# Patch embedding moved from a stage of its own into the scan layers, as eight products of 96 rows per group

## The edit

The stage and `proj` go. The images of a group are loaded by rows: partition (half, channel, row of the patch), 2 x 48 = 96 rows, the second half shifted by eight pixels, so that one product with a step of 16 elements takes two pixel columns of every patch. Eight products of 429 columns make the embedding; two further rows in the first one carry the bias and the position term. They go into `y_ps` in slots 3 and 4 of the second run of each round of the previous group (the call of `run` with `emb` set), and ScalarE copies the result into one of four `h0` tiles in slot 5. That tile serves the final sum too. The sums into `y_ps` move to slots 6, 7 and slot 1 of the next run, and `hc` gets eight buffers.

```diff
-        embed_patches(nc, x, tok_W, tok_b, tok_pos_emb, identity_ready, ident, proj_dram, dma["proj_stored"])
...
+        def load_images(sp, g):
+            i = g % 2
+            for half in range(2):
+                e0 = HALF_E * half
+                for c in range(CH):
+                    r0 = ROWS * half + PSZ * c
+                    for k in range(G):
+                        sp.dma_start(xg[i][r0:r0 + PSZ, k, :, 0:PH * PSZ - e0],
+                                     x[first_of(g) + k, c, :, e0:].rearrange("(w q) j -> q w j", q=PSZ)).then_inc(x_in[i], 16)
...
             def _(sp):
+                load_images(sp, 0)
                 for dst, src in loads:
                     sp.dma_start(dst, src).then_inc(loaded, 16)
+                sp.wait_ge(ones_made, 3)
+                sp.dma_start(w_tok[2 * ROWS + 1:2 * ROWS + 2, 0, :],
+                             prm["b_tok"].rearrange("(o d) -> o d", o=1)).then_inc(ones_in, 16)
+                for i in range(2):
+                    for k in range(G):
+                        sp.dma_start(
+                            xg[i][2 * ROWS:2 * ROWS + 1, k, :, :].rearrange("p w (j e) -> p (w j) e", e=PSZ)[:, :, 0:1],
+                            prm["pos"][0:1, 1:, :], allow_slow_non_contiguous=True).then_inc(ones_in, 16)
+                load_images(sp, 1)
...
+        def embed(pe, g, es):
+            pe.wait_ge(x_in[g % 2], every_image * (g // 2 + 1))
+            for e in es:
+                k = 2 * ROWS + 2 if e == 0 else 2 * ROWS
+                ins = pe.matmul(y_ps[:, 0:PATCHES], w_tok[0:k, e, :],
+                                xg[g % 2][0:k, :, :, :].rearrange("p g w (j e) -> p (g w j) e", e=PSZ)[:, :, e],
+                                start=(e == 0), stop=(e == HALF_E - 1))
+            if es[-1] == HALF_E - 1:
+                ins.then_inc(embedded, 1)
+
+        def take_embedded(act, g):
+            act.wait_ge(embedded, g + 1)
+            at_least(act, dec_mm, g - 3)
+            nc.scalar.activation(patches_of(h0[g % 4]), y_ps[:, 0:PATCHES].rearrange("d (g p) -> d g p", g=G),
+                                 ACT.Copy).then_inc(emb_read, 1)
+
-        def begin_y(pe, l, s):
+        def begin_y(pe, l, s, parts):
             at_least(pe, gelu_made, s)
+            pe.wait_ge(emb_read, parts)
...
             for i in (j, j + 1):
                 for k in range(2):
                     r, q = quarter(i, k)
-                    ins = pe.matmul(y_ps[32 * r:32 * (r + 1), 0:T], gather[:, q, :], hc[i % RING][:, k, :], start=False,
+                    ins = pe.matmul(y_ps[32 * r:32 * (r + 1), 0:T], gather[:, q, :], hc[i][:, k, :], start=False,
...
-            at_least(pool, summed, c - RING + 1)
-            nc.gpsimd.tensor_tensor(hc[r][:, :, :], h[r][:, :, :],
+            at_least(pool, summed, c - PAIRS + 1)
+            nc.gpsimd.tensor_tensor(hc[j][:, :, :], h[r][:, :, :],
...
             def round_of(i, taken, ahead):
-                run((0, 2 * i - 1, i), (1, 2 * i - 2, i - 2), (1, 2 * i, i - 1), taken)
+                run((0, 2 * i - 1, i), (1, 2 * i - 2, i - 2), (1, 2 * i, i - 1), taken,
+                    i + 1 if i + 1 < n else None)
...
         @block.sync
         def _(sp):
-            def load(g):
-                at_least(sp, h0c_mm, g)
-                for k in range(G):
-                    sp.dma_start(patches_of(h0, k), patches_from(g, k)).then_inc(h0_in, 16)
-
-            def again(g):
-                at_least(sp, dec_mm, g)
-                for k in range(G):
-                    sp.dma_start(patches_of(h0_again, k), patches_from(g, k)).then_inc(again_in, 16)
+            def images(g):
+                sp.wait_ge(embedded, g - 1)
+                load_images(sp, g)
...
+                if g + 4 < ngroup:
+                    images(g + 4)
                 store(g)
...
-                    if pairs is not None and j % 2 == 0:
-                        if j >= LAG_Y:
-                            if j == LAG_Y:
-                                begin_y(pe, pairs[0], pairs[1])
-                            sum_two(pe, pairs[1], j - LAG_Y)
-                        elif post is not None:
-                            sum_two(pe, post[1], PAIRS - LAG_Y + j)
+                    if pairs is not None and j == 6:
+                        begin_y(pe, pairs[0], pairs[1], parts_before_y(pairs))
+                        sum_two(pe, pairs[1], 0)
+                    if pairs is not None and j == 7:
+                        sum_two(pe, pairs[1], 4)
+                    if post is not None and j == 1:
+                        sum_two(pe, post[1], 6)
...
+                    if pairs is not None and j == 6:
+                        sum_two(pe, pairs[1], 2)
+                    if emb and j in (3, 4):
+                        if j == 3 and post is not None:
+                            pe.wait_ge(gelu_made, post[1] + 1)
+                        embed(pe, emb, range(HALF_E // 2 * (j - 3), HALF_E // 2 * (j - 2)))
```

More of the change, by code:

```diff
@@ L49, in wait_apart @@
     eng.wait_ge(sem, value)
[L53 to L214, removed]
-            def step(t, par, before):
-                for blk, nph in enumerate(NBLK):
-                    n = t * NB + blk
-                    at_least(act, acc_done, n - 1)
-                    for k in range(1, KC, 2):
-                        act.wait_ge(turned, n * KC + k + 1)
-                        nc.scalar.activation(pix[blk % 2][:, k, 0:nph * P], tp[:, (blk * KC + k) % 4, 0:nph * P],
-                                             ACT.Copy).then_inc(pix_odd, 1)
-                    if blk:
-                        take_product(n - 1, t, blk - 1, par, before)
-                    elif not isinstance(t, int) or t:
-                        take_product(n - 1, t - 1, NB - 1, 1 - par, None)
-            steps(act, step)
-            take_product(PW * NB - 1, PW - 1, NB - 1, (PW - 1) % 2, None)
-        @block.gpsimd
-        def _(pool):
-            def step(t, par, before):
-                pool.wait_ge(acc_copied, (t + 1) * NB)
-                pool.dma_start(out[t], res[par][:, :, :].rearrange("p b h -> p (b h)")).then_inc(stored[par], 16)
-            steps(pool, step)
-            pool.wait_ge(stored[0], 16 * (PW // 2 + 1))
-            pool.wait_ge(stored[1], 16 * (PW // 2))
@@ L249 @@
 RING = 4
-LAG_H, LAG_Y = 1, 4
+LAG_H = 1
+ROWS = CH * PSZ
+HALF_E = PSZ // 2
+PATCHES = G * NPATCH
 AT = dict(center=(0, None), var0=(1, None), dt=(4, 0), dt_sum=(5, 2), b=(6, 1), c=(7, 4), gelu=(2, 2), mix=(3, 3),
@@ L255, with ssm_layers @@
 EXP_LN_SET = "natural_log_exp_and_others"
-def ssm_layers(nc, prm, ident, proj_dram, h1_dram, ngroup=NGROUP):
+def ssm_layers(nc, prm, ident, x, h1_dram, ngroup=NGROUP):
     with ExitStack() as ctx:
@@ L290, in ssm_layers @@
         b_dec, cls0, cls1, pos0 = (cols[:, 10 + i:11 + i] for i in range(4))
-        h0 = sb("h0", [D, G, L])
-        h0_again = sb("h0_again", [D, G, L])
+        xg = [sb(f"xg{i}", [2 * ROWS + 2, G, PW, PH * PSZ]) for i in range(2)]
+        w_rows = sb("w_rows", [D, CH * PSZ * PSZ])
+        w_order = sb("w_order", [D, HALF_E, 2 * ROWS])
+        w_tok = sb("w_tok", [2 * ROWS + 2, HALF_E, D])
+        h0 = [sb(f"h0_{i}", [D, G, L]) for i in range(4)]
         h0c = sb("h0c", [D, T])
@@ L312, in ssm_layers @@
         h = [sb(f"h_ring{i}", [P, 2, T]) for i in range(RING)]
-        hc = [sb(f"hc{i}", [P, 2, T]) for i in range(RING)]
+        hc = [sb(f"hc{i}", [P, 2, T]) for i in range(PAIRS)]
         dx_ps = [ps(f"dx_ps{i}", [P, 1024]) for i in range(2)]
@@ L320, in ssm_layers @@
         loaded, s_pool, s_act, s_pe, s_dve = (sem(n) for n in ("loaded", "s_pool", "s_act", "s_pe", "s_dve"))
+        w_in, w_ordered, w_turned, w_made, ones_made, ones_in = (sem(n) for n in (
+            "w_in", "w_ordered", "w_turned", "w_made", "ones_made", "ones_in"))
+        x_in = [sem(f"x_in{i}") for i in range(2)]
+        first_of = lambda g: min(G * g, B - G)
+        def load_images(sp, g):
[7 more added lines that the diff above has]
+                                     x[first_of(g) + k, c, :, e0:].rearrange("(w q) j -> q w j", q=PSZ)).then_inc(x_in[i], 16)
+        every_image = 16 * 2 * CH * G
         with nc.Block() as block:
@@ L365, in _ @@
             def _(act):
+                act.dma_start(w_rows[:, :], prm["W_tok"]).then_inc(w_in, 16)
                 for dst, src in strided:
@@ L372, in _ @@
             def _(pe):
+                for e in range(HALF_E):
+                    pe.wait_ge(w_ordered, e + 1)
+                    ins = pe.transpose(dx_ps[0][0:2 * ROWS, e * D:(e + 1) * D], w_order[:, e, :], ident[:, :])
+                ins.then_inc(w_turned, 1)
                 pe.wait_ge(loaded, every)
@@ L388, in _ @@
             def _(dve):
+                nc.vector.memset(w_tok[2 * ROWS:2 * ROWS + 2, 0, :], 1.0).then_inc(ones_made, 1)
+                for i in range(2):
+                    nc.vector.memset(xg[i][2 * ROWS:2 * ROWS + 2, :, :, :].rearrange(
```

(102 more changed lines are left out.)

## The program it belongs to

```python
x: (128, 3, 176, 208)                      # patches of 16 x 16 pixels, 11 x 13 of them
patches = x.reshape(B, C, PW, P1, PH, P2).transpose(0, 2, 4, 3, 5, 1).reshape(B, PW * PH, P1 * P2 * C)
proj = einsum('bnp,dp->bnd', patches, W) + b           # 768 -> 128
h = concat([cls, proj]) + pos_emb; h = concat([cls_tok, h])
z = layernorm(h)
for i in range(2):                                     # scan layers
    A = -exp(A_log[i]); Bm = z @ W_B[i] + b_B[i]; Cm = z @ W_C[i] + b_C[i]
    dt = softplus(z @ W_dt[i] + b_dt[i])
    hs = scan over l of  hs = exp(dt * A) * hs + (dt * z) * Bm     # 128 x 16 states
    y = gelu(sum_n Cm * hs + D_skip[i] * z) @ W_mix[i] + b_mix[i]
    z = z + layernorm(y) * ln_g[i] + ln_b[i]
h = h + z @ W_dec + b_dec
h = h + ffn(layernorm(h))                              # attention, routing to 8 experts
```

## Where the time went without the edit

| | |
|---|---|
| median of 3 runs | 4023.2 us (4018.01 to 4031.05) |
| the profiled execution | 4027.07 us, span 4025.4 us, mean granted clock 0.948 |
| TensorE busy | 3591.3 us (89%) |
| VectorE busy | 2922.8 us (73%) |
| ScalarE busy | 2536.8 us (63%) |
| GpSimd busy | 2173.0 us (54%) |

### One profiled run, no edit

How to read it: one execution, slowest core, us unless ns; L and a number is a source line. 1 busy time by engine, 2 the same in 40 slices (tenths; PEclk the granted TensorE clock), 3 DMA queues, 4 the chain that set the end, 5 groups by cost and what they waited for, 6 DMA issues and landing times. The chain is left out here.

```text
span 4025.4 us, 82509 instructions
## 1 busy us (share of the span) xinstructions
PE 3591.3 (89%) x29335; PEld 1826.9 (45%) x29335; DVE 2922.8 (73%) x4131; ACT 2536.8 (63%) x4741; POOL 2173.0 (54%) x1574
## 2 busy tenths in 40 slices
PE   6995899999999999999999994799999999995998
PEld 4662233333332333333333331466666666664998
DVE  4543899999999999999999993244544444434665
ACT  2432778887787888887878872355555555542554
POOL 0002678888877888888788872023333333323444
PEclk9996999999999999999999995799999999977999
DMA  6531111111111111111111102111111111112332
GB/s 272 235 144 21 10 14 14 14 14 14 14 19 15 15 14 14 14 14 14 14 15 18 15 10 58 34 32 37 44 43 38 38 38 37 33 29 64 94 93 74
DMA packets 480129, 175.39 MB, mean 44 GB/s; under 512 B 403118, under 2 KB 464849, under 8 KB 475504
## 3 DMA queue, kind: packets, MB, share of 16 engines
q1 hardware_dynamic: 458976, 127.30, 15.0%
q0 software_dynamic: 14128, 38.06, 2.6%
q10 hardware_dynamic: 6624, 4.75, 0.4%
HBM read 120.32 MB, written 52.16 MB: 43 GB/s over the span
## 5 line engine op out<-in xcount | busy, mean ns | idle before, releaser
L504 POOL TENSOR_TENSOR hc<-h_ring,c_st 128x870 f32<-128x870 f32 x688 | 1286.3, 1877 | 395.6 <-DVE h_ring L496 323.3
L496 DVE TENSOR_TENSOR_SCAN h_ring<-a,dx_ps 128x870 f32<-128x870 f32 x688 | 1352.8, 1966 | 23.5
L481 ACT ACTIVATE a<-dt_ps,a_neg 128x432 f32<-128x432 f32 x1376 | 778.8, 618 | 159.4 <-PE dt_ps L440 150.2
L440 PE MATMUL dt_ps<-dt,spread 32*128 32x435 f32 x2752 | 831.8, 583 | 0.6 <-POOL dt L564 0.4
L440 PE MATMUL dx_ps<-dtx,spread 32*128 32x435 f32 x2752 | 694.0, 581 | 116.7 <-DVE h_ring L496 116.1
L489 DVE TENSOR_TENSOR dx_ps<-dx_ps,b_st 128x870 f32<-128x870 f32 x688 | 720.6, 1047 | 90.3 <-PE dx_ps L440 88.9
L1272 DVE TENSOR_REDUCE mx<-s_ps 128x4 f32<-128x580 f32 x320 | 243.8, 763 | 514.6 <-PE s_ps L1241 513.4
L440 PEld LDWEIGHTS dx_ps<-dtx,spread 32*128 32x128 f32 x2752 | 208.3, 185 | 587.5 <-DVE h_ring L496 383.1
L1347 POOL TENSOR_TENSOR oT<-o_sb,rec 128x290 f32<-128x290 f32 x128 | 99.8, 802 | 469.0 <-ACT rec L1339 469.0
L471 PE MATMUL y_ps<-hc,gather 128*32 128x435 f32 x2752 | 330.7, 553 | 16.3 <-POOL hc L504 16.3
L440 PEld LDWEIGHTS dt_ps<-dt,spread 32*128 32x128 f32 x2752 | 290.9, 185 | 101.5 <-ACT a L481 97.3
(11 more groups left out here) (289 smaller groups left out, 5925.1 us busy)
## 6 DMA issues: line engine op xcount, KB each, us to landing
slab<-in_x_dram SPq DMA_DIRECT2D x11, 4992.0 KB, 18.1
rows_c<-rows SPq DMA_DIRECT2D x152, 129.0 KB
h<-outb SPq DMA_DIRECT2D x43, 217.5 KB, 2.2
hT<-h SPq DMA_DIRECT2D x32, 290.0 KB, 3.1
h<-proj SPq DMA_DIRECT2D x129, 71.5 KB, 3.9
h_again<-proj SPq DMA_DIRECT2D x129, 71.5 KB, 3.9
proj<-res POOLq DMA_DIRECT2D x11, 832.0 KB, 12.2
hW<-h SPq DMA_DIRECT2D x32, 256.0 KB, 3.4
```

The costliest lines, as they stand in the source:

```text
L440: return pe.matmul(out, spread[32 * r:32 * (r + 1), q, :, :].rearrange("d e n -> d (e n)"), src[32 * r:32 * (r + 1), :], start=True, stop= ...
L481: nc.scalar.activation(a[r][:, k, :, 1:L], dt_ps[:, k, 0:T].rearrange("d (g l) -> d g l", g=G)[:, :, 1:L], ACT.Exp, scale=a_neg[:, l, 4 * ...
L496: nc.vector.tensor_tensor_scan(h[r][:, :, :].rearrange("p k t -> p (k t)"), a[r][:, :, :, :].rearrange("p k g l -> p (k g l)"), u, 0.0, AL ...
L504: nc.gpsimd.tensor_tensor(hc[r][:, :, :], h[r][:, :, :], c_st[l][:, :].rearrange("p (o t) -> p o t", o=1).broadcast_to([P, 2, T]), ALU.mul ...
```

## Timing with the edit

The kernel now needs 7.6% more time.

The change makes the kernel slower: 4329.6 us median (4314.2 to 4350.3) against 4027.1 us (median of the four executions now on record), ratio 1.0756 with a 95% interval of 1.0705 to 1.0807. Forecast were 3943 us and a range up to 4060.

The account below looks back on a forecast made before the run. VectorE was taken to bound the scan layers. From 4023 us, a net 295 us saved at the start and 215 us added by stalls (5 us a round, 43 rounds) gave 3943 us, between 3840 and 4060.

Parts of the forecast that it names:

- forecast to grow by 5 us: Scan layers: stalls from the products and crowded slots add 5 us per round, over 43 rounds 215 us.
- longer setup: Start: image loads about 8 us, weight turning, ones rows and eight products 15 us; called 25, leaving a net gain of 295.
- A product was taken at 0.93 us: Scan, slots 3 and 4: a product is two passes, 0.93 us start to start, eight 7.4 us per round.
- strongest contrary case: Scan products: TensorE reads pixels sixteen elements apart at half rate, another 7 us a round, about 4240 us; slower had 0.14.
- a slower outcome: Whole kernel: slower by over 0.3%, chance 0.14; faster by over 0.3% had 0.80, within 0.3% 0.06.
- VectorE was taken as the bound: Scan layers: VectorE busy 490.68 of 500 us, 47.8 us per round; TensorE busy 457.04, leaving 4.1 us per round.
- overrun of the two slots with products: Slots 3 and 4: 5.6 us of TensorE each against VectorE's 3.0; they overrun 5.3 us, about 3 stall VectorE.
- TensorE's lead of one slot: Scan: TensorE runs ahead by at most the two dx buffers, about one slot, hiding the rest of the 5.3 us overrun.
- The crowded slots 6 and 7: Skip product, three sums and the decoder's three products bunch, 8.7 us, while TensorE is no longer ahead: 2 us more.
- The image loads: Scan: they have a round's time to land, and the patch loads they replace go away; no cost counted per round.

## Looking back

### Why the prediction was wrong

The main cause is the operand's step. Each of the eight embedding products reads every sixteenth pixel, and at the full clock TensorE takes such a pass of 429 columns at 0.72 us instead of 0.36. With the same eight products reading neighbouring pixels the kernel took 4042 us instead of 4330 (ratio to before 1.004, interval 1.001 to 1.007): 287 us of the 387 us by which the forecast was missed. The Trainium skill ("SBUF — State Buffer", section "Door 1: The DMA port swizzle", its note on cachelines) says that SBUF has 16-byte lines and that reads want at least two hits on a line. The trace agrees in part: at the full clock a step of two fp32, two hits, takes 0.41 us, a step of four, one hit, 0.76. The same note's conclusion that a step of four fp32 is free doesn't hold here; the measurement decides.

The second cause is TensorE's clock in the scan stage, for which the forecast had no term. It was granted at 0.99 before and at 0.88 after.

A round is two runs of eight slots, one group's worth of work. It was forecast to grow by 5 us and grew by 13.6, from 47.8 to 61.4. Of the 8.6 us too many, 6.4 went with the step (61.4 us against 55.0 packed); the other 2.2 belong to the placement and the clock.

Step by step:

- **The embedding stage was said to bring 320 us, less 25 for a longer setup.** Right: the first scan work of VectorE came 283 us earlier, 295 were said.
- **A product was taken at 0.93 us from start to start, eight at 7.4 us a round.** Mis-sized, and this carries the miss. The figure was read off a product that stands alone between others. Products in a row of their own kind run at 0.72 us packed; with the step of 16 they take 1.44 us, 11.5 us a round. The possibility was in the prediction as its strongest contrary case, with 7 us a round and 4240 us; alone it measured 6.4 us a round. The chance given to a slower outcome, 0.14, was small for something that no row of before could price: no matmul of that kernel's scan stage steps through its moving operand.
- **VectorE was taken as the bound, with some stalls added.** The sum was at hand and not made. TensorE was busy 43.7 us of a 47.8 us round; 7.4 more are 51.1, above VectorE's round even with perfect placement, and 11.5 more are 55.2. With the strided products spread two to a slot over four slots the round was 56.1 us. That is near the sum, but not made up as the sum says: TensorE was busy 52.7 us of it and idle 3.5. It was busy 94% of the time and VectorE 84%: TensorE had become the bound.
- **Of the overrun of the two slots with products, 3 us were to reach VectorE, the rest to be hidden by TensorE's lead of one slot.** Wrong in size. The two slots were reckoned at 5.6 us of TensorE each; they took 9.15 and 8.2 us, with the step in both and the clock low in part of them. Together that is 11.4 us more than the 6.0 us in which VectorE works through two pairs, and VectorE waited 10.8 of it (5.6 and 5.2). Hardly any lead was left: the products go into the bank that the gelu reads, so they start after it, and TensorE had just waited 0.85 us for the gelu. Putting the products two to a slot over four slots was worth 199 us with the step and 106 us packed. In both cases TensorE issued the same matmuls and was busy with them for less time, 52.7 us a round instead of 57.6 and 47.1 instead of 50.9, while its clock went from 0.88 to 0.98 and from 0.94 to 0.99, and its idle time hardly moved (3.9 to 3.5 us and 4.1 to 4.4). By those mean clocks, an estimate, TensorE stood at the half clock for some 14 us of a round with four strided products to a slot and some 3 with two. So most of what four to a slot cost reads as time at the low clock and not as a lead used up, though no run held the clock fixed.
- **The crowded slots 6 and 7 were given 2 us a round, as an aftermath of the products.** The size was near, the reason wrong; the 8.7 us of TensorE work that it was read from measured 7.7 us (1244.73 to 1252.45, from the skip product to the end of the next spreads, in the kernel with only its sums moved). With the kernel before and only its sums moved to slots 6, 7 and 1 the time was 4173 us, 142 us or 3.2 us a round slower, without any product. TensorE's waits were no longer in sum (76 against 83 us in 1000), but the same matmuls kept it busy 47.0 us a round instead of 43.7, and its granted clock was 0.90 instead of 0.99, with stretches at 0.50 such as the 9 us from 1261 to 1270. The Trainium skill ("TensorE: Matmul & The Clock Gate", "What's actually happening") states that the clock is throttled by default and released by activity; this trace agrees: the clock fell to 0.50 after TensorE had waited, and was back at 1.00 after it had been busy for the whole of those 9 us. What decides whether it falls stays open. The sum of the waits alone doesn't (76 us at 0.90, 83 us at 0.99), nor does how close they stand: with packed products two to a slot the same waits, equally far apart, left it at 0.99. What the crowding costs by itself was not measured, since no run held the clock up without adding work.
- **The image loads were said to have time to land.** Right: with one product instead of eight, all loads in place, the stage was as long (2237 us) as with the sums regrouped and no image loads at all (2243 us).

The parts add up on the scan stage, which grew by 578 us in the profiled executions: 136 from the regrouped sums, 148 more from eight packed products in two slots, 294 more from their step. Against that stand 283 us saved at the start. So with packed reads the change nearly breaks even, and with packed reads in four slots it gains: that kernel took 3936 us in its one execution. Both read the wrong pixels and leave out the bias and position term; what it would cost to bring the right ones side by side was not tried.

### What to carry to other kernels

Before work is moved into a stage that one engine bounds, add it to the busy time of the engine that will do it, per round; if the sum passes the round, the slack is used up whatever the placement. It is a screen and not a forecast: for the same matmuls the busy time itself moved by 3 to 5 us a round, and the granted clock with it, so the clock of each variant has to be read beside its busy time. Price a matmul by how its moving operand is read: at the full clock a step of three fp32 costs, one of four or more doubles the pass, and the row that gives the price must be one in the same surroundings. What has to make room for the new work is a change of its own: here moving the sums cost half of what the removed stage brought.

### What the runs showed of the hardware

- A pass of 429 columns, fp32, 96 rows, by step of the moving operand in elements, at the full clock: 0.36 us read in runs of 143; 0.41 at 1 (in runs of 13) and 2; 0.59 at 3; 0.76 at 4 and 8; 0.78 at 5; 0.72 at 16.
- Strided at 16, a pass takes 0.72 us at the half clock too, and so does a packed one (0.71 us, granted clock 0.50). At the half clock the step costs nothing, and strided products lose nothing by a low clock; the spreads behind them do (1.09 us against 0.63).
- The clock didn't go by the sum of the waits: with 76 us of waits in 1000 it was granted at 0.90, with 83 us otherwise placed at 0.99. It didn't go by their distances either: with waits of 1.1, 0.85 and 0.76 us within 7.5 us it fell in the kernel with only the sums moved, and stayed at 1.00 where packed products stood between the same waits.
- In eight kernels with rounds of 47.8 to 61.4 us TensorE's idle time stayed between 3.5 and 4.4 us a round.
